# Late loads in quarters, the first scan row by halves, the last row's product with C on GpSimd

**Trace summary.** One profiled execution on the slowest core, in us unless ns is written; L12 is line 12 of the kernel. 1 busy time (PEld: TensorE's weight loads), 2 busy tenths in 40 slices (PEclk: granted clock), 3 DMA queues, 4 the chain that ended last, 5 costly groups with the idle time before them and its releaser, 6 DMA issues.

```text
span 895.2 us, 11969 instructions; the slowest of 8 cores (885.2 to 895.2 us)
## 1 busy us (share of the span) xinstructions
PE 743.8 (83%) x4361; PEld 496.0 (55%) x4361; DVE 690.1 (77%) x831; ACT 574.2 (64%) x782; POOL 577.3 (64%) x285
## 2 busy tenths in 40 slices
PE   2997887999999999799994999986776666667688
PEld 2786654555555554578752656554454434435476
DVE  4922564767766664785848999999999889999986
ACT  5335365767677777614547677777778887777751
POOL 2601164888878888400005999999688789999940
PEclk9999898999999999899995899996555699898879
DMA  8998365243243110106001499988777979899772
GB/s 257 321 252 220 72 168 162 84 143 108 57 146 107 49 38 1 42 1 188 1 21 52 103 203 201 218 193 176 207 157 135 289 175 177 176 189 186 150 169 94
DMA packets 41106, 127.31 MB, mean 142 GB/s; under 512 B 5572, under 2 KB 5960, under 8 KB 40664
## 3 DMA queue, kind: packets, MB, share of 16 engines
q1 hardware_dynamic: 30472, 80.16, 29.2%
q0 software_dynamic: 10576, 46.40, 28.6%
HBM read 66.05 MB, written 21.04 MB: 97 GB/s over the span
## 4 chain that ended last, share of the span: by engine, by line
PE 58%; DVE 12%; issue 9%; POOL 8%; DMA 7%; ACT 6%; SPq 1%; DVEq 0%; POOLq 0%; ACTq 0%
PE ps L1400 25%; PE ps L1430 14%; PE ps L1528 7%; DVE area_h L1293 6%; PE ps L1757 5%; POOL area_s L734 5%; PE ps L1512 3%; DMA area_acc<-area_w 3%; DMA qk_keep<-k_stack 2%; DVE area_acc L1302 2%; DMA k_stack<-qk_keep 2%; POOL xdT L734 2%; DMA area_dt<-cond 1%; PE ps L1413 1%; POOL area_acc L745 1%
## 5 line engine op out<-in xcount | busy, mean ns | idle before, releaser
L734 POOL TENSOR_TENSOR area_s<-area_u,area_s 128x1024 f32<-128x1024 f32 x86 | 230.0, 2888 | 110.1 <-DVE area_u L1284 106.8
L1757 PE MATMUL ps<-ident,area_h 128*128 128x128 f32 x992 | 169.0, 325 | 90.3 <-DVE area_acc L1302 60.2
L1757 PEld LDWEIGHTS ps<-ident,area_h 128*128 128x128 f32 x992 | 137.9, 168 | 160.3 <-DVE area_acc L1302 91.5
L1293 DVE TENSOR_TENSOR_SCAN area_h<-ps,area_s 128x1024 f32<-128x1024 f32 x86 | 195.6, 2280 | 10.0 <-ACT ps L975 5.4
L886 ACT ACTIVATE area_h<-ps,mask_col 128x512 f32<-128x512 f32 x256 | 157.9, 689 | 55.3 <-PE ps L1400 53.5
L1176 DVE CUSTOM_DVE_ANT_0 area_s<-ps,area_dt 128x1024 f32<-128x1024 f32 x116 | 137.7, 1217 | 59.8 <-PE ps L1400 59.8
L677 POOL TENSOR_TENSOR area_s<-area_s,area_h 128x1024 f32<-128x1024 f32 x48 | 114.7, 2390 | 9.9 <-ACT area_h L886 3.1
L1400 PE MATMUL ps<-k_stack,q_stack 96*128 96x512 f32 x256 | 89.0, 430 | 11.7 <-DMA k_stack<-qk_keep 8.0
L1400 PE MATMUL ps<-q_stack,k_stack 98*128 98x512 f32 x256 | 90.0, 424 | 3.0 <-DMA q_stack<-max_lo 1.5
L937 ACT ACTIVATE area_w<-ps,C_nat 128x512 f32<-128x512 f32 x80 | 53.9, 688 | 41.5 <-PE ps L1757 39.9
L975 ACT ACTIVATE ps<-area_w,negA 128x1024 f32<-128x1024 f32 x64 | 71.7, 1121 | 10.5 <-DVE area_h L1293 9.9
(11 more groups left out here) (205 smaller groups left out, 1370.3 us busy)
## 6 DMA issues: line engine op xcount, KB each, us to landing
area_acc<-area_w POOLq DMA_DIRECT2D x15, 1280.0 KB, 10.3
area_s<-b_rows SPq DMA_DIRECT2D x32, 512.0 KB, 5.8
area_acc<-area_qk POOLq DMA_DIRECT2D x8, 1280.0 KB, 9.8
area_acc<-area_dt POOLq DMA_DIRECT2D x7, 1280.0 KB, 10.6
area_acc<-cond_w SPq DMA_DIRECT2D x12, 512.0 KB, 7.2
q_stack<-qk_keep SPq DMA_DIRECT2D x48, 128.0 KB, 2.6
k_stack<-qk_keep SPq DMA_DIRECT2D x48, 128.0 KB, 3.0
area_u<-cond_w SPq DMA_DIRECT2D x8, 512.0 KB, 12.0
```

What stands on the lines that cost most here:

```text
L734: pool.tensor_tensor(dbu(k), U[:, k // STEPS * DL + dl, :], bb[:, q, :], ALU.mult).then_inc(s_dbu.sem, 1)
L1293: v.tensor_tensor_scan(out=hs[:, r % 2, dl, :], data0=banks(2 * (dl % 2)), data1=dbu(k), initial=0.0, op0=ALU.mult, op1=ALU.add).then_inc( ...
L1757: last = nc.tensor.transpose(ps[:, 4 + n % 2, dl * P:(dl + 1) * P], hs[:, r % 2, dl, n * P:(n + 1) * P], ident[:, :])
```

**Old kernel.**

| | before |
|---|---|
| median of 3 runs | 903.62 us (899.76 to 909.99) |
| profiled execution, its own time | 896.9 us |
| its span, slowest core (core 1) | 895.2 us |
| all cores' spans | 885.2 to 895.2 us |
| TensorE busy | 743.8 us (83%) |
| VectorE busy | 690.1 us (77%) |
| GpSimd busy | 577.3 us (64%) |
| ScalarE busy | 574.2 us (64%) |
| chain that ended last | PE 58%, DVE 12%, issue 9%, POOL 8%, DMA 7%, ACT 6% |

**Computes.**

```python
# block 0: attention, then a conditioned projection
xn = layer_norm(x, norm_w, norm_b)
q, k, v = (xn @ w + b for each)                      # 16 heads of 32
att = softmax(einsum('bnhl,bmhl->bnmh', q, k) + mask)
y = einsum('bnmh,bmhl->bnhl', att, v)
h = layer_norm(y, ...) * (1 + scale) + shift
x = x + silu(h) @ out_w + out_b
# block 1: the state space block
xn = layernorm(x) * (1 + scale) + shift
x_in, z = split(xn @ in_proj_w.T)                    # 1024 channels each
u = silu(causal_conv4(x_in) + conv_b)
dt_r, B, C = split(u @ x_proj_w.T, [64, 80])         # 64, 16 and 16 columns
dt = softplus(dt_r @ dt_proj_w.T + dt_proj_b)
h[t] = exp(dt * A) * h[t-1] + dt * u * B[t]          # per channel and state
y[t] = sum over the 16 states of h[t] * C[t]
y = (y + u * D_param) * silu(z)
out = x + gate * (y @ out_proj_w.T)
```

**Patch.**

- The load of out_proj (2 MB, wpg_raw) and of x (2 MB, X) are each cut into four quarters of 512 KB; the quarters are issued by SyncE, one a head, behind that head's stack load (out_proj at heads 1 to 4, x at heads 5 to 8). Stack loads move ahead of the condition's loads.
- The last in-projection tile, its convolution and silu, the x_dbl product, and dt, decay, dt * u * B and scan of the first two steps of row 0 are done in halves of 512 tokens.
- The last scan of row 31 is done in two halves. Row 31 isn't flipped: GpSimd multiplies it by channels with a row of C that a DMA copied to all partitions, the sum of the rows before is flipped to PSUM, and VectorE adds the product there. GpSimd, not VectorE, adds row 30's scaled tiles. The flips use four banks in place of two, and the silu of z and its table load come earlier.

`half_made`, `made` and `half_of` only count semaphores and cut columns; waits elsewhere change by the two extra signals.

```diff
-LAST_BANKS, FLIP_BANKS = (4, 5, 0, 1), (2, 3)
+FLIP_BANKS = (0, 1, 4, 5)
...
-            sp.wait_ge(*s_fe.at(FRONT - N0_UNITS))
-            sp.dma_start(wpg_raw, opT.rearrange("(k p) c -> p k c", p=P)).then_inc(s_opl.sem, 16)
             sp.wait_ge(*s_gr.at(1))
             sp.dma_start(gate_rows, gate_st[:, :]).then_inc(s_gate.sem, 16)
             sp.wait_ge(*s_gate.at(16))
             sp.dma_start(gate_w, gate_rows.rearrange("k p -> (k p)").partition_broadcast(P)).then_inc(s_opl.sem, 16)
             for head in range(1, H):
                 place_rows(head)
-                for i, at in zip(range(COND_EARLY + COND_PACED, COND), (1, 1, 3, 4, 5, 6)):
+                done = head - 1
+                if done < H - STACKS:
+
+                    sp.wait_ge(*s_rf.at(RING_AT["probs", (done + 1) * NT - 1, 1] + 1))
+                    load_stack(done + STACKS, done % STACKS)
+                for i, at in zip(range(COND_EARLY + COND_PACED, COND), (1, 2, 3, 4, 5, 6)):
                     if at == head:
                         load_cond(i)
-                done = head - 1
-                if done < H - STACKS:
-
-                    sp.wait_ge(*s_rf.at(RING_AT["probs", (done + 1) * NT - 1, 1] + 1))
-                    load_stack(done + STACKS, done % STACKS)
+                if 1 <= head < 5:
+
+                    sp.wait_ge(*s_fe.at(FRONT - N0_UNITS))
+                    sp.wait_ge(*s_opl.at(16 * head))
+                    rows = slice(2 * (head - 1) * P, 2 * head * P)
+                    sp.dma_start(wpg_raw[:, 2 * (head - 1):2 * head, :], opT[rows, :].rearrange("(k p) c -> p k c", p=P)
+                                 ).then_inc(s_opl.sem, 16)
+                if head == 5:
+                    sp.dma_start(ob_bc, out_b.partition_broadcast(P)).then_inc(s_ob.sem, 16)
+                if 5 <= head < 9:
+
+                    sp.wait_ge(*s_cb.at(1))
+                    if head > 5:
+                        sp.wait_ge(*s_x.at(16 * (head - 5)))
+                    rows = slice(2 * (head - 5) * P, 2 * (head - 4) * P)
+                    sp.dma_start(X[:, 2 * (head - 5):2 * (head - 4), :], x[rows, :].rearrange("(n p) d -> p n d", p=P)
+                                 ).then_inc(s_x.sem, 16)
...
-            sp.wait_ge(*s_xde.at(1))
-            sp.dma_start(b_rows, xdT[DTR:DTR + NS, :]).then_inc(s_bst.sem, 16)
-            sp.wait_ge(*s_bst.at(16))
+            for th in range(TB):
+                sp.wait_ge(*s_xde.at(th + 1))
+                sp.dma_start(b_rows[0:NS, half_of(th)], xdT[DTR:DTR + NS, half_of(th)]).then_inc(s_bst.sem, 16)
+                sp.wait_ge(*s_bst.at(16 * (th + 1)))
+                sp.dma_start(bb[:, 0, half_of(th)], b_rows[0:1, half_of(th)].rearrange("a t -> (a t)").partition_broadcast(P)
+                             ).then_inc(s_bb[0].sem, 16)
+            sp.dma_start(b_rows[NS:NS + 1, :], xdT[XD - 1:XD, :]).then_inc(s_bst.sem, 16)
...
+            sp.wait_ge(*s_dbu.at(made(DL * (DG * NS - 1))))
+            sp.wait_ge(*s_bst.at(48))
+            sp.dma_start(bb[:, 0, :], b_rows[NS:NS + 1, :].rearrange("a t -> (a t)").partition_broadcast(P)
+                         ).then_inc(s_bb[0].sem, 16)
...
-                if head == 0:
-                    pool.dma_start(X, x.rearrange("(n p) d -> p n d", p=P)).then_inc(s_x.sem, 16)
-                    pool.dma_start(ob_bc, out_b.partition_broadcast(P)).then_inc(s_ob.sem, 16)
                 if 2 <= head < 6:
                     q = head - 2
-                    if q == 0:
-                        pool.wait_ge(*s_opl.at(32))
+                    pool.wait_ge(*s_opl.at(16 * (q + 2)))
...
+            def inject_half(k, th):
+                pool.wait_ge(*s_du.at(half_made(k, th)))
+                pool.wait_ge(*s_bb[0].at(16 * (th + 1)))
+                pool.tensor_tensor(dbu(k)[:, half_of(th)], U[:, k, half_of(th)], bb[:, 0, half_of(th)], ALU.mult
                                    ).then_inc(s_dbu.sem, 1)
...
+            def scale_last(t):
+
+                n = ORDER[t]
+                if t == 0:
+                    pool.wait_ge(*s_bb[0].at(16 * (NS + 2)))
+                pool.wait_ge(*s_h.at(made(DG * STEPS + (n >= HALF))))
+                columns = slice(n * P, (n + 1) * P)
+                pool.tensor_tensor(hs[:, 1, :, columns], hs[:, 1, :, columns],
+                                   bb[:, 0, columns].unsqueeze(1).to_broadcast([P, DL, P]), ALU.mult).then_inc(s_lr.sem, 1)
+
+            def add_scaled(t):
+
+                n = ORDER[t]
+                i = DMA_SUMS.index(n)
+                pool.wait_ge(*s_ad.at(16 * (DG * NS - 2)))
+                pool.wait_ge(*ch_taken(DG * NS - 2, n))
+                pool.tensor_tensor(acc[n][:, 1, :], acc[n][:, 1, :], part(DG * NS - 2)[:, i * 512:(i + 1) * 512], ALU.add
+                                   ).then_inc(s_lr.sem, 1)
+
+            low_weights(0)
+            scale_last(0)
+            scale_last(1)
+            low_weights(1)
+            scale_last(2)
+            for t in range(len(DVE_TILES), NT):
+                add_scaled(t)
+                scale_last(t)
...
+            def last_in(th):
+
+                n, columns = ND - 1, half_of(th)
+                act.wait_ge(*s_ip.at(ND + th))
+                act.wait_ge(*s_cv.at((DC - 1) * (n - 1)))
+                nc.scalar.activation(xin[:, n % 2, DC - 1 + th * 512:DC - 1 + (th + 1) * 512], ps[:, in_bank(n) + th, :], ACT.Copy
+                                     ).then_inc(s_xe.sem, 1)
+                act.wait_ge(*s_u.at(n - 1))
+                nc.scalar.activation(cv[:, n % 2, columns], ps[:, in_bank(n) + th, :], ACT.Identity,
+                                     scale=col("cw", n * DC + DC - 1), bias=col("cb", n)).then_inc(s_c0.sem, 1)
...
+            def keep_x_dbl(th):
+
+                act.wait_ge(*s_xd.at(th + 1))
+                nc.scalar.activation(xdT[0:XD, half_of(th)], ps[0:XD, 4 + th, :], ACT.Copy).then_inc(s_xde.sem, 1)
...
+            def soft_half(n, th):
+
+                to, made_here = half_of(th), half_made(n, th)
+                act.wait_ge(*s_dp.at(made_here))
+                nc.scalar.activation(dtmp[n][:, to], ps[:, DT_BANK[n] + th, :], ACT.Relu, scale=-1.0,
+                                     bias=below_cap[:, n:n + 1]).then_inc(s_dm.sem, 1)
+                act.wait_ge(*s_dm.at(made_here))
+                nc.scalar.activation(dtmp[n][:, to], dtmp[n][:, to], ACT.Exp, scale=-1.0, bias=cap[:, 0:1]
+                                     ).then_inc(s_de.sem, 1)
+                act.wait_ge(*s_de.at(made_here))
+                nc.scalar.activation(dtmp[n][:, to], dtmp[n][:, to], ACT.Ln, bias=1.0).then_inc(s_dl.sem, 1)
+
+            def decay_half(n, th):
+
+                act.wait_ge(*s_dt.at(half_made(n, th)))
+                nc.scalar.activation(ps[:, 2 * n + th, :], dT[n][:, half_of(th)], ACT.Exp, scale=negA[:, n * NS:n * NS + 1]
+                                     ).then_inc(s_da.sem, 1)
...
-            soft(0)
-            soft(1)
-            decay(0, 0)
+            for th in range(TB):
+                if th:
+                    keep_x_dbl(1)
+                for n in range(HALVED):
+                    soft_half(n, th)
+                for n in range(HALVED):
+                    decay_half(n, th)
             soft(2)
-            decay(0, 1)
             soft(3)
             decay(0, 2)
...
+                    if r * DL + dl == DG * STEPS - 1:
+                        nc.scalar.preload_act_table_set("silu_and_others")
...
-            for n in ACT_TILES[DL - 1:]:
-                scale_by_c(2 * NS - 2, n)
-            nc.scalar.preload_act_table_set("silu_and_others")
             silu_z(NT // 2)
+            silu_z(NT // 2 + 1)
+            scale_by_c(2 * NS - 2, ACT_TILES[DL - 1])
 
 
             for t in range(NT):
-                if t < NT // 2 - 1:
-                    silu_z(NT // 2 + t + 1)
+                if t == 1:
+                    scale_by_c(2 * NS - 2, ACT_TILES[DL])
+                    silu_z(NT // 2 + 2)
+                    silu_z(NT // 2 + 3)
...
+            def dt_half(n, th):
+                to = half_of(th)
+                dve.wait_ge(*s_dl.at(half_made(n, th)))
+                v.scalar_tensor_tensor(out=dT[n][:, to], in0=ps[:, DT_BANK[n] + th, :], scalar=col("dtb", n),
+                                       in1=dtmp[n][:, to], op0=ALU.add, op1=ALU.max).then_inc(s_dt.sem, 1)
+                dve.wait_ge(*s_dt.at(half_made(n, th)))
+                v.tensor_tensor(U[:, n, to], U[:, n, to], dT[n][:, to], ALU.mult).then_inc(s_du.sem, 1)
+
+            def scan_half(k, th):
+                to = half_of(th)
+                dve.wait_ge(*s_da.at(half_made(k, th)))
+                dve.wait_ge(*s_dbu.at(half_made(k, th)))
+                if th:
+                    dve.wait_ge(*s_h.at(half_made(k, 0)))
+                v.tensor_tensor_scan(out=hs[:, 0, k, to], data0=ps[:, 2 * k + th, :], data1=dbu(k)[:, to],
```

(165 more changed lines are left out.)

104 lines of the change are left out of this document (58 added, 46 removed).

**Estimate beforehand.** The prediction took three changed stretches to lie on the chain that sets the end: attention 6.4, first scan row 4 and ending 5 us, together 15.4 us from 903.6, so 888 us, with a range of 880 to 898.

**After the run.** New time over old: 1.0208, so slower.

The changed kernel took 918.99 us (median of 4 runs, 918.35 to 920.69) against 903.43 us (899.76 to 909.99). The ratio on record is 1.0208 with a 95% interval of 1.0161 to 1.0254; the two medians alone give 1.017. So it is slower by about 2%. The prediction said 888 us. Some executions, whatever the kernel, ran longer at a lower granted clock on some cores; they are left out of all medians and ratios here, and of a trace with such cores only the other cores are read, which are then named.

The account below looks back on a forecast made before the run.

Parts of the forecast that it names:

- 6.4 us in attention: Attention: waits for a key stack (4.87 us) and a row of maxima (1.49 us) go with 512 KB quarters; 6.4 us.
- 4 us at the first scan row: First scan row: halved convolution gives 2 us, first projection and softplus pieces 2 more; TensorE's flips start 4 us sooner.
- 5 us at the end: Last scan to the end: first projection 3.5 to 4 us sooner, perhaps 1.5 us from fewer flips; 5 us.
- strongest objection: Eight quarters delay rows of maxima by 11.9 us, GpSimd costs the tail 9 us: 909 us; slower by over 1%, chance 0.05.
- the term of 3.5 to 4 us: Last scan to first projection: only half the scan, a GpSimd product, one add and the gate remain; 3.5 to 4 us sooner.
- The end: the pace: Last projections: four flips of 0.60 us leave TensorE's paced stretch, of which perhaps 1.5 us shows.
- The rows between: What lies between the three changed stretches was forecast to stay as it was.
- GpSimd as the new bottleneck: Ending, part of the objection: GpSimd, slowed by VectorE, gives the tail's 5 us back and 4 more.

**Why the prediction was wrong.**

The forecast was 888 us, from three gains: 6.4 us in attention, 4 us at the first scan row, 5 us at the end. The kernel took 918.99 us, 15.6 more than before. The main cause is the order of copies on SyncE's queue, in two places that the forecast put at nothing. Late condition weights cost attention 17.9 us (229.8 us with them late, 211.9 with them early and all else kept), so that it grew by 14.3 us net. A late row of C made the stretch from the last scan to the first projection 10.5 us longer net.

**Attention: the gain came, and a larger loss with it.** The step said that one head's wait for its key stack and another's for its row of maxima, 6.4 us in all, would go with the small loads. They went: on core 1, 4.9 and 1.5 us became 0.2. But the change also moved the six late loads of condition weights (512 KB each) from ahead of the stack load to behind it, and the second one from head 1 to head 2. VectorE uses them in pairs at fixed steps and meets each pair before it has landed: 10.5 us of new waits on core 0. They stop TensorE, and after the one looked at closely its granted clock stayed at 0.50 for 4 us of work; the heads concerned take 19.8 to 22.2 us in place of 15.3. This is shown by trial: with those loads put back and all else kept, VectorE's waits vanished, attention took 211.9 us (215.9 before the change and 229.8 after it, on the same four cores), and the ratio to the kernel before went from 1.0208 to 0.9997. Moved alone in the kernel before, they made it slower, at a ratio of 1.0240 (interval 1.0123 to 1.0357). The forecast read the swapped lines as part of making room for the quarters and did not ask who waits for the loads that went to the back. Its strongest objection looked at the wrong victim: it had the quarters delay the rows of maxima by 11.9 us in all, and in the changed kernel TensorE waits for these rows on no core.

Two more things about this step. The swap was not needed: with it undone, TensorE's wait for the key stack stayed at 1.0 us or less, and with the swap alone that wait was 2.3 to 5.1 us. And the 6.4 us were read from the slowest core, which had the largest waits; over the eight cores their median is 3.3 us, and with the weights early attention gained 4.0 us (215.9 to 211.9).

**The end: a mechanism rightly sized, whose input came late.** The step said that the first projection would come 3.5 to 4 us sooner, since the product with C is made by channels and only half a scan stands ahead of it. It took for granted that the row of C lies in the on-chip memory by then. The copy stands in SyncE's program behind the reload of the first half's output, which waits for an adding DMA; it was issued at 872.07, 3.2 us after the last scan's end, shared the queue with 2 MB and landed at 883.3. GpSimd idled 15.28 us, and the stretch grew from 7.4 to 17.9 us. With that one copy issued ahead of the reload the stretch was 3.6 us, 3.8 less than before the change, and on one chip the time fell from 919.98 to 907.71 us. So the term of 3.5 to 4 us was right, and the missing term was 14.3 us (17.9 - 3.6).

**The end: the pace.** Four flips of 0.60 us less were to show as 1.5 us. The projections took 29.9 us before and 29.3 in the changed kernel, 0.6 less; with the row of C in time they took 30.0 to 30.3 us, and VectorE then waits 0.5 to 4.1 us, by core, for the reload of the first half's output. So this term gave 0.6 us at most. Why the changed kernel, in which VectorE has no such wait, shows 0.6 and not 1.5 us was not looked into.

**The first scan row: right in kind, half in size.** The step said that halves would bring TensorE's first flips 4 us forward; 1.7 were measured (146.9 to 145.2), and 3.0 on core 1 (148.7 to 145.7), from which the forecast was read. On core 1, counted from ScalarE's copy of the seventh channel tile (446.79 before, 457.65 changed), the first softplus piece starts after 14.3 us in place of 20.6, so 6.3 us sooner. Of these 3.8 are given back before the first flip (28.3 us in place of 24.5). ScalarE copies the second half of the projection at 477.49, only after eight pieces of the first half, so the second half's softplus starts at 479.28, and GpSimd waits 4.58 us for the second half of the row of B; but GpSimd's other input was ready only at 482.89, 0.6 us before that wait ended, so the copy itself cost little. ScalarE is busy 28.24 us in 38 where it was 25.05. The forecast named ScalarE's extra pieces but gave them no number of their own. The windows, before and then changed, core 1:

```profile
454.00:492.00 38.00, 24.75 (x57) 10.44 (x56) 24.33 (x19) 25.05 (x24) 11.96 (x6) 0.67 0.14 42
```

```profile
463.00:501.00 38.00, 23.69 (x68) 10.82 (x68) 29.03 (x29) 28.24 (x36) 13.01 (x8) 0.78 0.13 43
```

**The rows between** were forecast unchanged and are (365.7 and 365.5 us).

**GpSimd as the new bottleneck** was the other half of the objection: slowed by VectorE, it was to cost the ending 9 us. It didn't: its products and sums take 1.5 us each in the ending, 3 us a tile, and with the row of C in time the projections follow each other at 3.2 us.

With both orders mended the kernel was 0.8% faster than before (0.9924, interval 0.9849 to 0.9998), 9.3 us by the medians on that chip (892.28 against 901.54). By the stretches the forecast 15.4 us were too much by the scan row's 2.3 us, the pace's 1.5 and 2.4 in attention (4.0 and not 6.4), which leaves 9.2; the interval is too wide to say more.

**What to carry to other kernels.**

When copies change places on a queue, list for each one that goes backwards who waits for it, at what step, and when it will now land; here it would have shown the first loss. A new copy belongs ahead of any wait in its queue that it doesn't need: its cost is not its duration but the wait that it stands behind. And a wait that stops TensorE is to be priced by how much longer the whole head becomes, clock included: here 10.5 us of VectorE's waits on core 0 made three heads 18.2 us longer (19.8 + 22.1 + 22.2 - 3 x 15.3). Last, a gain read from the slowest core is not the gain of all: the next core sets the time as soon as this one is quicker.

**What the runs showed of the hardware.**

A TensorE idle time of 4.50 us was followed by some 4 us at a granted clock of 0.50 while it was busy again (194 to 198 us). The same 512 KB copy to all partitions took 5.5 us beside an adding DMA of 1280 KB on GpSimd's queue, and 11.2 us when it was issued 0.5 us behind a 2 MB load on its own queue.
